# A bf16 copy of x in HBM for the second key half of an attention and FFN kernel

## What was changed

A scratch copy `xbh` of the second half's chunks is written in bf16 from SBUF while the batch's queries are projected, and `xh_load` reads it, with 8 KB to a partition, in place of the f32 original; the four loads no longer wait for one another. In the first batch the loads of `w3` and of `wt` wait for these stores. At the batch change the `x_load`s are issued one after another, the second one behind the last `PT` transposes. At the beginning of a phase the third pair's first scores are put ahead of the first pair's `attend`, on TensorE, VectorE and ScalarE.

```diff
+    xbh = scratch("xbh", [B * 4 * 128, 8 * TBW], BF16)
...
+            def xc_store(b, k):
+                row = (b * 4 + SEQ[b][k] - 4) * 128
+                e.wait_ge(x_ld[k], 16 * (b + 1))
+                e.dma_start(out=xbh[row:row + 128, :].rearrange("p (c t) -> p c t", c=8),
+                            in_=XC[SEQ[b][k]]).then_inc(xc_st[SEQ[b][k] - 4], 16)
...
             def xh_load(b, k):
-                c = k + 4
-                e.dma_start(out=XC[k], in_=xf[b * D:(b + 1) * D,
-                                              c * TBW:(c + 1) * TBW].rearrange(
-                                "(c p) t -> p c t", p=128)).then_inc(xh_ld[k], 16)
+                row = (b * 4 + k) * 128
+                e.wait_ge(xc_st[k], 16 * (b + 1))
+                e.dma_start(out=XC[k], in_=xbh[row:row + 128, :].rearrange(
+                                "p (c t) -> p c t", c=8)).then_inc(xh_ld[k], 16)
...
             e.wait_ge(p_mm, NQP)
+            e.wait_ge(xc_st[0], 16)
+            e.wait_ge(xc_st[1], 16)
             e.dma_start(out=w3s[:], in_=rows(w3t, 0, 8)).then_inc(w3_ld, 16)
...
-                e.wait_ge(s_mm, 8 * (G0 + NP) - 3)
-                xh_load(b, 0)
+                for k in range(4):
+                    e.wait_ge(s_mm, 8 * (G0 + NP) - 3 + k)
+                    xh_load(b, k)
                 for t in range(2):
                     xs_bias(G0 + NP - 1, t)
-                e.wait_ge(s_mm, 8 * (G0 + NP) - 2)
-                xh_load(b, 1)
...
-                for k in range(2, 4):
-                    e.wait_ge(s_mm, 8 * (G0 + NP) - 3 + k)
-                    e.wait_ge(xh_ld[k - 2], 16 * (b + 1))
-                    xh_load(b, k)
...
                 if b + 1 < B:
-                    for k in range(2):
-                        e.wait_ge(s_mm, 8 * L + 5 + k)
-                        x_load(b + 1, k)
+                    e.wait_ge(s_mm, 8 * L + 5)
+                    x_load(b + 1, 0)
...
                 if b + 1 < B:
-                    e.wait_ge(s_mm, 8 * L + 7)
-                    x_load(b + 1, 2)
+                    e.wait_ge(pt_ld[3], 16 * (L + 1))
+                    x_load(b + 1, 1)
                 for t in range(2):
                     residual(L, t)
+                if b + 1 < B:
+                    e.wait_ge(x_ld[1], 16 * (b + 2))
+                    x_load(b + 1, 2)
...
-                        e.wait_ge(x_ld[k - 2], 16 * (b + 2))
+                        e.wait_ge(x_ld[k - 1], 16 * (b + 2))
                         x_load(b + 1, k)
...
                 if b == 0:
                     q_store(0, 0)
+                    xc_store(0, 0)
+                    xc_store(0, 1)
                     q_store(0, 1)
+                    xc_store(0, 2)
+                    xc_store(0, 3)
                 for pi in range(3):
                     q_store7(b, pi)
+                    if b > 0 and pi < 2:
+                        xc_store(b, 4 + 2 * pi)
+                        xc_store(b, 5 + 2 * pi)
                     if b == 0 and pi == 0:
+                        e.wait_ge(xc_st[2], 16)
+                        e.wait_ge(xc_st[3], 16)
                         e.wait_ge(w_mm, 28)
                         w_load1(0)
...
                     for G in range(G0, G0 + NP):
-                        scores(G, 0)
+                        if G != G0 + 2:
+                            scores(G, 0)
                         if hf == 1 and G >= G0 + 3:
                             ffn(G - 3, 0)
                         scores(G, 1)
                         if hf == 1 and G >= G0 + 3:
                             ffn(G - 3, 1)
+                        if G == G0 + 1:
+                            scores(G0 + 2, 0)
                         if G > G0:
                             attend(G - 1)
```

More of the change, by code:

```diff
@@ L74, in build_nc @@
         x_ld, xh_ld = sems("x_ld", 8), sems("xh_ld", 4)
+        xc_st = sems("xc_st", 4)
         wt_ld, wt2_ld = sems("wt_ld", 2), sems("wt2_ld", 2)
@@ L475, in scores @@
                             e.wait_ge(s_ev, 2 * (2 * G + t - 1) + j // 2 + 1)
-                        if t == 0 and j == 2 and p >= 2:
+                        if (t == 0 and p > 2 or t == 1 and p == 2) and j == 2:
                             e.wait_ge(o_dv, 5 * (G - 2) + 4)
@@ L521, in attend @@
                 product(5, R2, TV2, True, False)
-                last = E_ % NP == NP - 1
-                e.wait_ge(s_ev, 4 * (E_ + (1 if last else 2)))
+                if E_ % NP == 0:
+                    e.wait_ge(s_ev, 4 * E_ + 10)
+                elif E_ % NP == NP - 1:
+                    e.wait_ge(s_ev, 4 * E_ + 4)
+                else:
+                    e.wait_ge(s_ev, 4 * E_ + 8)
                 product(2, R1, TV1, True, False)
@@ L874, in neg_max @@
                 e.wait_ge(s_ev, 4 * G + 2 * t + 2)
+                e.wait_ge(v_step, steps[0])
                 step(e.tensor_scalar(out=col(smx(t, 3)), in0=col(smx(t, 0)),
@@ L1031, in vector @@
                         p = G - G0
-                        if hf == 0:
-                            if p >= 2:
+                        if p == 0:
+                            scores_out(G, 0, 0)
+                            scores_out(G, 0, 1)
+                            if hf == 0:
                                 row_term(G, 0)
[L1035 to L1038, removed]
                             neg_max(G, 0)
-                            if p == 0 and ph == 0:
+                            if ph == 0:
                                 w_quant(6)
-                            elif p == 0:
+                            else:
                                 vt_sum(ph, 0)
[L1044 to L1049, removed]
                             scores_out(G, 1, 0)
-                            if p < 2:
+                            if hf == 0:
                                 row_term(G, 1)
@@ L1054, in vector @@
                             neg_max(G, 1)
-                            if p == 0 and ph == 0:
+                            if ph == 0:
                                 w_quant(7)
                                 vt_sum(ph, 0)
-                            elif p == 1:
-                                p_sums(G - 1)
[L1060 to L1068, removed]
+                            else:
+                                vt_sum(ph, 1)
+                        elif p == 1:
+                            scores_out(G, 0, 0)
+                            scores_out(G, 0, 1)
+                            if hf == 0:
+                                row_term(G, 0)
+                            neg_max(G, 0)
+                            if ph == 0:
+                                vt_sum(ph, 1)
+                            scores_out(G, 1, 0)
+                            scores_out(G, 1, 1)
+                            p_sums(G - 1)
+                            if hf == 0:
+                                row_term(G, 1)
+                            neg_max(G, 1)
+                            scores_out(G + 1, 0, 0)
+                            vt_sum(ph, 2)
+                            scores_out(G + 1, 0, 1)
+                            attend_out(G - 1, 0)
+                            if hf == 0:
+                                row_term(G + 1, 0)
+                            neg_max(G + 1, 0)
+                            attend_out(G - 1, 1)
+                            vt_sum(ph, 3)
+                            for k in range(2, 5):
+                                attend_out(G - 1, k)
+                        elif hf == 0:
+                            if p > 2:
+                                row_term(G, 0)
+                                scores_out(G, 0, 0)
+                                scores_out(G, 0, 1)
+                                neg_max(G, 0)
+                                p_sums(G - 1)
+                                row_term(G, 1)
+                                scores_out(G, 1, 0)
+                            else:
+                                row_term(G, 1)
+                                scores_out(G, 1, 0)
+                                p_sums(G - 1)
+                            scores_out(G, 1, 1)
+                            neg_max(G, 1)
+                            for k in range(5):
+                                attend_out(G - 1, k)
+                        elif p == 2:
+                            scores_out(G, 1, 0)
+                            norm1(G - 2, 0)
+                            p_sums(G - 1)
+                            scores_out(G, 1, 1)
+                            neg_max(G, 1)
+                            norm1(G - 2, 1)
+                            a_scale(G - 2, 0)
+                            for k in range(3):
+                                attend_out(G - 1, k)
+                            quant(G - 2, 0)
+                            attend_out(G - 1, 3)
+                            a_scale(G - 2, 1)
+                            attend_out(G - 1, 4)
+                            quant(G - 2, 1)
@@ L1069, in vector @@
```

(96 more changed lines are left out.)

## The computation

```python
Q = x @ W1 + b1;  K = x @ W2 + b2;  V = x @ W3 + b3
scores = einsum('bse,bte->bst', Q, K) / sqrt(1024)
a = einsum('bst,bte->bse', softmax(scores), V) @ W4 + b4
x = layernorm(x + a)
# ternary FFN
w_scale = mean(abs(weight)) + 1e-8
wq = clip(round(weight / w_scale), -1, 1)
a_scale = max(abs(x), axis=-1) + 1e-8
aq = round(clip(x / a_scale * 127, -128, 127))
y = einsum('bsi,oi->bso', aq, wq) * (w_scale * a_scale / 127)
x = layernorm(x + y)
```

## The kernel as it stood

| what | value |
|---|---|
| median of 3 runs | 2584.56 us (2582.27 to 2799.68) |
| the profiled execution's own time | 2577.62 us |
| its span, slowest core | 2576.1 us (cores: 2560.3 to 2576.1) |
| PE busy | 2388.0 us, 93% |
| DVE, ACT, POOL busy | 62%, 47%, 26% |
| chain that ended last | PE 81%, DMA 8%, DVE 5%, issue 3% |
| mean granted TensorE clock | 0.97 on each core |
| HBM read, written | 214.45 MB, 121.63 MB |

### Its profile

The page is one execution under the profiler, slowest core; times in us unless marked ns, Lnnn a source line. Parts: engine busy times, 40 slices in busy tenths (PEclk is TensorE's granted clock), DMA queues, the critical chain, the costliest instruction groups (busy, mean ns, idle before and its releaser), DMA issues.

```text
span 2576.1 us, 36792 instructions; the slowest of 8 cores (2560.3 to 2576.1 us)
## 1 busy us (share of the span) xinstructions
PE 2388.0 (93%) x10954; PEld 1071.1 (42%) x10954; DVE 1609.4 (62%) x2838; ACT 1203.5 (47%) x1867; POOL 675.3 (26%) x522
## 2 busy tenths in 40 slices
PE   7989899999699899999768999999997989999996
PEld 3434344444244344444323434444443434444442
DVE  2736755555346787777456565545552678878777
ACT  1132434343235677777442233433432467777775
POOL 2000332322103233333220022222320233333332
PEclk9999999999799999999889999999998999999998
DMA  9953686867814666665894236776683356666563
GB/s 166 194 154 115 161 199 168 190 175 188 147 42 107 144 164 164 161 163 160 166 163 125 90 98 168 181 168 196 172 183 79 82 130 158 161 162 164 162 153 116
DMA packets 452258, 388.84 MB, mean 151 GB/s; under 512 B 345952, under 2 KB 388960, under 8 KB 451552
## 3 DMA queue, kind: packets, MB, share of 16 engines
q1 hardware_dynamic: 376048, 183.04, 32.8%
q0 software_dynamic: 75872, 201.35, 30.2%
q10 hardware_dynamic: 144, 2.10, 0.3%
HBM read 214.45 MB, written 121.63 MB: 130 GB/s over the span
## 4 chain that ended last, share of the span: by engine, by line
PE 81%; DMA 8%; DVE 5%; issue 3%; SPq 1%; ACT 1%; POOL 1%; another core or an unknown queue 0%; DVEq 0%; ACTq 0%; POOLq 0%
PE ps L479 29%; PE ps L510 28%; PE ps L500 8%; PE ps L307 5%; PE ps L391 4%; PE ps L404 4%; DMA aqT<-aqb 3%; DMA PT<-Pb 3%; PE ps L293 1%; PE ps L557 1%; SPq L1691 1%; DVE scor L856 1%; DMA wsa<-wt 1%; DMA w2s<-w2t 1%; DVE PS L897 1%
## 5 line engine op out<-in xcount | busy, mean ns | idle before, releaser
L479 PE MATMUL ps<-xc,qtt 128*128 128x512 bf16 x4096 | 898.8, 379 | 3.7 <-DVE scor L856 3.7
L479 PEld LDWEIGHTS ps<-xc,qtt 128*128 128x128 bf16 x4096 | 400.3, 98 | 488.2 <-issue 5.9
L1260 ACT ACTIVATE Pb<-scor,stats 128x2048 bf16<-128x2048 f32 x128 | 255.9, 1999 | 506.5 <-DVE stats L880 425.6
L856 DVE TENSOR_SCALAR_CACHE_REDUCE scor<-ps 128x1024 f32<-128x1024 f32 x256 | 310.8, 1222 | 214.6 <-PE ps L479 214.2
L500 PE MATMUL ps<-wqT,aqT 128*128 128x512 fp8e4 x1024 | 245.7, 396 | 77.5 <-DMA aqT<-aqb 56.0
L510 PE MATMUL ps<-VTm,PS 128*128 128x512 bf16 x1024 | 244.2, 393 | 66.1 <-DVE PS L897 59.0
L1282 ACT ACTIVATE Pb<-scor,stats 128x2048 bf16<-128x2048 f32 x128 | 256.3, 2002 | 11.9
L1517 POOL TENSOR_TENSOR xs<-xs,bob 128x1024 f32<-128x1024 f32 x64 | 150.4, 2350 | 362.7 <-DVE junk L865 362.6
L510 PE MATMUL ps<-VP,PT 128*128 128x512 bf16 x1024 | 242.3, 379 | 2.0 <-ACT O L1294 2.0
L1537 POOL TENSOR_TENSOR xr<-xr,O 128x1024 f32<-128x1024 f32 x64 | 151.0, 2373 | 317.8 <-DVE O L923 317.7
L510 PE MATMUL ps<-VP,PS 128*128 128x512 bf16 x1024 | 231.5, 379 | 0.0
(11 more groups left out here) (170 smaller groups left out, 2873.1 us busy)
## 6 DMA issues: line engine op xcount, KB each, us to landing
qtt<-qts POOLq DMA_DIRECT2D x64, 512.0 KB, 5.7
xs<-xt POOLq DMA_DIRECT2D x64, 512.0 KB, 5.8
xbo<-xs POOLq DMA_DIRECT2D x64, 512.0 KB, 4.8
o1h<-O SPq DMA_DIRECT2D x32, 1024.0 KB, 5.4
xs<-xbo POOLq DMA_DIRECT2D x64, 512.0 KB, 4.8
xr<-o1h POOLq DMA_DIRECT2D x32, 1024.0 KB, 6.2
out<-xr SPq DMA_DIRECT2D x64, 512.0 KB, 3.5
xc<-xf POOLq DMA_DIRECT2D x16, 1024.0 KB, 17.9
```

The costliest lines, as they stand in the source:

```text
L479: mm = e.matmul(ps[:, j, :], qtt[(G + 1) % 2][:, c, t * 128:(t + 1) * 128], XC[j][:, c, :], start=(c == 0), stop=(c == 7))
L856: e.tensor_scalar(out=scor[:, t, jp * 1024:(jp + 1) * 1024], in0=ps[:, 2 * jp:2 * jp + 2, :], scalar1=1.0, scalar2=NEG_BIG, op0=MUL, op1=MAXO,
L1260: e.activation(out=Pb[:, t, :], in_=scor[:, t, :], func=AF.Exp, scale=INV32, bias=col(smx(t, 4)), accum_out=col(smx(t, 5))).then_inc(e1_ac, 1)
```

## Timing with the edit

The edit cost 0.7% of the run time.

The changed kernel took 2599.54 us (median of 17 runs), the kernel before 2583.10 us beside it: a ratio of 1.007 (95% interval 1.005 to 1.0091). It is a little slower, not faster. Ratios in this document leave disturbed runs out, so they can differ a little from the ratio of two medians.

The account below looks back on a forecast made before the run. TensorE, 93% busy, was taken to set the time, so only its gaps could be won: 39 (half changes) + 6 (phase beginnings) + 8 (batch change) - 8 (start) = 45 us, 1.7%, giving 2538 us, range 2515 to 2566.

Parts of the forecast that it names:

- The half changes: TensorE's gap at each of two half changes shrinks to about 5 us; 17 us plus 2 us of clock each, 39 us gained.
- The 2 us of clock at each: At each half change, the slow-clocked product behind the gap comes nearer to 3.62 us, gaining 2 us.
- The start: At the kernel's start, the added stores and later weight loads may cost 8 us.
- The batch change: At the batch change, one casting load instead of three during the 16.7 us transpose wait gives 8 us back.
- The beginnings of phases: At and near phase beginnings, the third pair's scores hide about 6 of 14 us of waits for probability sums.
- The strongest way to the other side: All four loads fall on the last transposes, the gap stays, stores delay the start, serial loads the next batch; about 2600 us.

## Looking back

### Why the prediction was wrong

The forecast was 2538 us (2515 to 2566), 45 us faster; the change measured 2599.54 us against 2583.10, a ratio of 1.007 (1.005 to 1.0091). The main cause is one moved DMA issue that the forecast left out: in the second half of each batch, the load of the next pair's query tile (512 KB) now goes out just as the transposes of the quantized activations and of P do. With that load alone put back to its old place, behind the sums of P, the changed kernel took 2543.47 us (0.9838 of the kernel before); with that load alone moved, the kernel before took 2663.20 us (1.0264).

How a load that nobody waits for costs time shows in one pair on the slowest core of the profiled run. The load, and a transpose of the quantized activations issued 0.03 us behind it, took 14.9 us each to land, where the medians before were 4.8 and 3.3. VectorE stood still for 7.86 us before it could write the next activations; the update of O behind that came late, and TensorE waited 3.86 us before the next pair's scores. Behind this wait 16 matmuls took 5.30 us instead of 3.61, at a mean granted clock of 0.68 (1 is the upper level, 2.4 GHz, 0.5 the lower, 1.2 GHz).

In the second-half pairs TensorE of that core waited so ten times in batch 1 and five times in batch 2, 45.1 us in all. Its busy time there rose by 32.3 us for nearly the same number of matmuls, while the mean granted clock of these stretches went from 0.98 to 0.95 and 0.97. The two together are most of the 89.7 us by which the stretches grew (548.2 to 602.1 and 556.7 to 592.5); 8.7 us more is longer waits for the transposes at the end of batch 1. A read of 256 KB into a tile that nothing uses, at the early moment, slowed the kernel before in the same way (2639.36 us, 1.0206); right behind the old place of the query load it did nothing (2587.02 us, 1.0011).

The Trainium skill, in "DMA: Bandwidth & Descriptors", section "Queues, rings and completion order", says that each DMA engine takes turns between the queues for which it has work. The trace agrees as far as it goes: the load comes from GpSimd's queue, the transposes from SyncE's, and with 0.03 us between their issues both landed late, after 14.9 us each against medians of 4.8 and 3.3 us before.

Point by point:

- *The step that failed* is a term that the sum put at nothing without a reason. The sum prices the half changes, the beginnings of phases, the batch change and the start; the steady pairs of the second half, 1100 us of the kernel, were taken as untouched, though the change moves a DMA issue in nearly each of them. They grew by 89.7 us on the slowest core of the profiled run; the median core grew by 14.7 us in batch 1 and by nothing in batch 2, but the slowest sets the time. The moved load cost the kernel 56 us (2599.54 with it, 2543.47 without). A moved issue of a transfer needs a row of its own: what else is on the DMA engines at its new moment.
- *The half changes, forecast 39 us.* Right in mechanism, 30 us in size: the two stretches fell from medians of 88.6 and 87.8 us to 75.6 and 70.4. The waits fell from 23.59 to 9.62 us and from 21.32 to 4.16, where about 5 was forecast for each. The 2 us of clock at each did not come back: the product behind the gap took 5.90 and 5.30 us after 6.50 and 5.75; a gap, though a shorter one, is still ahead of it. The kernel before with the copy alone took 2553.09 us (0.9869).
- *The start, forecast 8 us longer.* It stayed (medians 250.4 and 249.2 us): the 4 MB of stores found room. On the slowest core the wait of 10.4 us on the projections went, and one of 7.3 us for VectorE took its place.
- *The batch change, forecast 8 us shorter.* The stretch from the first query projection on is 6.2 us shorter (199.3 to 193.1), but not in the way named: the longest wait for a transpose, 16.7 us, was still 16.1 us on the slowest core, and 9.3 to 27.5 us over the cores. The forecast put it down to three casting loads. The trace before has two of them in flight then, and with them a 2048 KB load of `A`, which the change leaves there; with one casting load the load of `A` still falls on the transposes, and took 32.6 us to land where it took 18.0.
- *The beginnings of phases, forecast 6 us.* They can't be told apart in the changed kernel. With the query load put back, the second-half pairs were about 6 us shorter than before in each batch (541.7 for 547.8 us, 552.8 for 558.9), the first-half pairs not (414.9 for 412.5, 411.5 for 412.3); in the first 110 us of the second half of batch 2, TensorE's waits came to 10.5 us before and to 5.8 then (slowest core of each). That would be about twice the forecast; that it is the third pair's new order was not tried by itself.
- *The strongest way to the other side* named the right kind of harm, loads that fall on transposes, and by luck nearly the right time (2600 us): it placed the harm at the half changes, which got shorter.

With the query load put back the whole comes to 2543.47 us, 5 us above the 2538 forecast. That the sum comes so near is partly luck, as its terms missed in both directions: the half changes gave less than forecast, the start cost nothing, the pairs of the second half gave more. The term that was missing, 56 us, was larger than the whole gain of 45 that was forecast.

What stays open is why one core falls into the late order and another does not. Cores 1 and 7 lost 54 and 53 us in the second-half pairs of batch 1, core 4 lost 7, with the same program. The 0.03 us between load and transpose is no accident of one pair: between 840 and 1250 us it is the same in ten of the eleven pairs of core 1, and in none of core 4, where the load is 0.90 to 2.43 us ahead in all but the first. In each of these ten pairs the two issues come 0.11 and 0.14 us after VectorE has ended its write of `aqb`, and GpSimd's issue ahead of the load, a read of `xs`, ends with that write too. The transpose has to wait for the write, the load does not by its program; what holds GpSimd there no run shows, and none set the distance by itself.

### What to carry to other kernels

Before a DMA is issued earlier, list what will be in flight at its new moment, small transposes with a chain behind them above all; a transfer that nobody waits for can hold back one for which everybody waits. When a change in a few rare places makes a kernel of equal cores spread apart, look at the steady loop first: compare the same pair on the slowest and the fastest core. And when a buffer is needed early for one iteration, move its load for that iteration alone.

### What the runs showed of the hardware that was not expected

The lateness seems to keep itself up. As the trace reads, VectorE's late work delays GpSimd's additions and so its next query load, which falls again on the transposes; no run broke this loop at one place alone. Some cores ran so for most of a half, others left it or never entered, and cores with equal work ended at 2524.0 to 2622.7 us.

Half the bytes did the same: the read of 256 KB, in pieces of 256 bytes where the query load has pieces of 512, took 10.3 us at the early moment and 5.2 us at the late one, and the query load of 512 KB 13.1 us at the early moment (slowest core) and 4.8 us at the late one. In these cases the landing time followed the moment more than the size.
